# Splitting dt, B and C of a Mamba chunk together, and spreading C from two f32r parts

**Profile.** The page is one execution under the profiler, slowest core; times in us unless marked ns, Lnnn a source line. Parts: engine busy times, 40 slices in busy tenths (PEclk is TensorE's granted clock), DMA queues, the critical chain, the costliest instruction groups (busy, mean ns, idle before and its releaser), DMA issues. The chain is left out here.

```text
span 2996.6 us, 29444 instructions
## 1 busy us (share of the span) xinstructions
PE 2848.0 (95%) x9840; PEld 1759.4 (59%) x9913; DVE 2602.5 (87%) x2406; ACT 1846.1 (62%) x2488; POOL 899.2 (30%) x455
## 2 busy tenths in 40 slices
PE   8999999999999999999999999999999999999731
PEld 7788878878878886444444444444444444444520
DVE  7888888888888884059999999999999999999998
ACT  6888888888888884145555545455555454555543
POOL 5100000000000002025445455554454554544454
PEclk9999999999999999999999999999999999999955
DMA  9999999999999999788888888888888889888511
GB/s 340 355 360 362 368 365 359 369 366 358 368 371 361 361 361 328 282 298 296 295 296 286 291 290 291 308 293 294 297 287 292 291 290 308 293 296 273 174 57 37
DMA packets 232253, 911.43 MB, mean 304 GB/s; under 512 B 22051, under 2 KB 84453, under 8 KB 231589
## 3 DMA queue, kind: packets, MB, share of 16 engines
q1 hardware_dynamic: 206612, 825.81, 76.3%
q10 hardware_dynamic: 24704, 82.57, 8.8%
q0 software_dynamic: 784, 1.17, 0.1%
HBM read 898.58 MB, written 10.88 MB: 304 GB/s over the span
## 5 line engine op out<-in xcount | busy, mean ns | idle before, releaser
L1094 PE MATMUL acc<-adjb,node_h 128*128 128x512 f32 (+1 forms) x3120 | 1357.9, 584 | 2.4 <-DVE weighted L953 0.6
L870 DVE TENSOR_TENSOR adj_lo<-adjb,adj_hi 128x1536 fp32r<-128x1536 f32 (+1 forms) x520 | 889.9, 1729 | 183.7 <-ACT adj_hi L577 180.1
L1094 PEld LDWEIGHTS acc<-adjb,node_h 128*128 128x128 f32 x3120 | 591.3, 191 | 676.0 <-issue 661.3
L474 POOL TENSOR_TENSOR ysum<-ysum,weighted 128x1024 f32<-128x1024 f32 (+1 forms) x320 | 737.6, 2305 | 763.4 <-DVE weighted L953 510.8
L577 ACT ACTIVATE adj_hi<-adjb 128x1536 fp32r<-128x1536 f32 (+1 forms) x520 | 745.7, 1451 | 186.8 <-PE acc L1087 113.1
L938 DVE TENSOR_TENSOR_SCAN hist<-decay,state,drive 128x512 f32<-128x512 f32 (+1 forms) x640 | 766.5, 1239 | 1.6 <-ACT decay L635 0.4
L635 ACT ACTIVATE decay<-dt,Aneg_c 128x512 f32<-128x512 f32 (+1 forms) x640 | 419.7, 703 | 332.4 <-DVE hist L938 259.7
L1085 PE MATMUL acc<-adj_hi,item_lo 128*128 128x512 f32 (+1 forms) x1560 | 613.6, 393 | 4.6 <-DVE adj_lo L870 4.5
L1086 PE MATMUL acc<-adj_lo,item_hi 128*128 128x512 f32 (+1 forms) x1560 | 611.0, 392 | 0.0
L1087 PE MATMUL acc<-adj_hi,item_hi 128*128 128x512 f32 (+1 forms) x1560 | 601.3, 385 | 0.0
L922 DVE TENSOR_TENSOR drive<-dtu,b_rep 128x1024 f32<-128x1024 f32 (+1 forms) x320 | 388.4, 1214 | 34.6 <-DVE hist L938 0.9
(11 more groups left out here) (138 smaller groups left out, 1790.5 us busy)
## 6 DMA issues: line engine op xcount, KB each, us to landing
adjb<-in_adj_main SPq DMA_DIRECT2D x988, 768.0 KB, 6.0
b_rep<-b_dram ACTq DMA_DIRECT2D x152, 512.0 KB, 5.5
adjb<-in_adj_last SPq DMA_DIRECT2D x52, 408.0 KB, 4.5
x_in<-in_x SPq DMA_DIRECT2D x19, 256.0 KB, 6.7
x_dram<-x_s SPq DMA_DIRECT2D x19, 256.0 KB, 6.6
x_in<-x_dram SPq DMA_DIRECT2D x19, 256.0 KB, 4.9
out_rows<-x_in SPq DMA_DIRECT2D x19, 256.0 KB, 7.0
node_h<-in_featT SPq DMA_DIRECT2D x3, 1280.0 KB, 8.7
```

Of the source, the lines that this page charges most:

```text
L474: nc.gpsimd.tensor_tensor(y, y, weighted[m % 2][:, :, 0:w], ALU.add).then_inc(summed, 1)
L870: nc.vector.tensor_tensor(adj_lo[:, slot, :, 0:w], adjb[:, slot, :, 0:w], adj_hi[:, k % SPLIT, :, 0:w].bitcast(F32), ALU.subtract).then_in ...
L1094: ins = nc.tensor.matmul(acc[par][:, 0:w], node_h[:, cols], adjb[:, slot, j, 0:w], start=(t == 0), stop=False)
```

**Timings so far.**

| what | before |
|---|---|
| time, median of 3 runs | 2999.17 us (2998.27 to 2999.58) |
| the profiled execution's own time, and its span | 2998.36 us, 2996.6 us |
| busy over the span: PE, DVE, ACT, POOL | 95%, 87%, 62%, 30% |
| 2000 to 2080 us of the span: PE, DVE, ACT, POOL busy | 79.43, 77.54, 43.39, 39.89 us |
| 2880 to 2996 us: PE, DVE busy | 29.62, 104.95 us |
| starts of the dt part L743, 20 of them | 1277.4 to 2902.7 us |

**Computes.**

```python
# layer 0: x = x + relu(adj @ (item_feat @ W_item.T + b_item) + user part)
# layer 1: x = x + mamba(layernorm(relu(adj @ h @ gcn_w + gcn_b)))
u = silu(conv(h @ w_in[:, :256]) + conv_b)
dbc = u @ w_xp                                  # 8 columns dt, 16 B, 16 C
dt = softplus(dbc[:, :8] @ w_dt + b_dt)
dA = exp(dt[:, :, None] * A[None])              # 256 channels x 16 states
dBu = dt[:, :, None] * B[:, None, :] * u[:, :, None]
# scan over the nodes: hst = dA*hst + dBu;  y = hst @ C
y = (y + u * D_skip) * silu(z)
out = y @ w_out
```

**Modification.** Before, the parts were made as follows: ScalarE scaled 32 rows by a sign (L743), copied B (L748), rounded all rows to bf16 (L751), and rounded the rest again (L753); VectorE made the f32r dt parts (L1009), the rest (L1013) and the third bf16 part (L1017). After, the rows stand twice, on partitions 0 to 63 and 64 to 127. ScalarE copies B and rounds all 128 rows to f32r; VectorE subtracts the rounded from the exact on the upper 64 rows. The dt product and the C product both read this one tile of 128 rows; for dt the weights are zero on the rows that aren't dt's. The weights of the C product were a bf16 tile of 128 x 128 for each state; they are now one f32r column per state, read 128 times with step zero.

```diff
-FRONT_DVE = ["scaled", "norm_lo", "dt_pair", "bc_rest", "bc_low", "dt_sum", "dt", "dtu"]
-LAST_FRONT = {5: "norm_lo", 10: "bc_low", 13: "dt_sum", 14: "dtu"}
+FRONT_DVE = ["scaled", "norm_lo", "dbc_lo", "dt_sum", "dt", "dtu"]
+LAST_FRONT = {5: "norm_lo", 13: "dt_sum", 14: "dtu"}
...
-        w_dt_pair = place("layer1", "w_dt_pair", [4 * RANK, DI], F32R)
+        w_dt_pair = place("layer1", "w_dt_pair", [P, DI], F32R)
...
-        pick = place("layer1", "pick", [P, NS, P], BF16)
+        pick_raw = place("layer1", "pick_raw", [P, NS])
+        pick = place("layer1", "pick", [P, NS], F32R)
...
@@ scalar, n == 9
                         act.wait_ge(front_pe, pe_at(f, "dbc"))
-                        nc.scalar.activation(rest_s[0:4 * RANK, 0:w].bitcast(F32R), misc[0][0:4 * RANK, 0:w],
-                                             ACT.Identity, scale=dt_rule_c[:, 1:2]).then_inc(front_act, 1)
                         if f >= 1:
                             act.wait_ge(b_stored, f * 16)
-                        nc.scalar.activation(rest_s[32:64, 0:w], misc[0][32:64, 0:w], ACT.Copy).then_inc(front_act, 1)
+                        nc.scalar.activation(b_s[32:64, 0:w], misc[0][32:64, 0:w], ACT.Copy).then_inc(front_act, 1)
                         if f >= 2:
                             act.wait_ge(c_spread, (f - 1) * NS)
-                        nc.scalar.activation(parts[par][:, 0:w], misc[0][:, 0:w], ACT.Copy).then_inc(front_act, 1)
-                        act.wait_ge(front_dve, dve_at(f, "bc_rest"))
-                        nc.scalar.activation(parts[par][64:128, 0:w], rest_s[64:128, 0:w],
-                                             ACT.Copy).then_inc(front_act, 1)
+                        nc.scalar.activation(dbc_parts[par][:, 0:w], misc[0][:, 0:w], ACT.Copy).then_inc(front_act, 1)
                         store_b(f)
@@ vector, n == 9 and 10
-                        dve.wait_ge(front_act, act_at(f, "bc_hi"))
-                        nc.vector.scalar_tensor_tensor(out=dt_pair[:, 0:w], in0=misc[0][0:4 * RANK, 0:w],
-                                                       scalar=dt_rule_c[:, 0:1], in1=rest_s[0:4 * RANK, 0:w],
-                                                       op0=ALU.mult, op1=ALU.add).then_inc(front_dve, 1)
-                        nc.vector.tensor_tensor(rest_s[64:128, 0:w], misc[0][64:128, 0:w], parts[par][64:128, 0:w],
-                                                ALU.subtract).then_inc(front_dve, 1)
-                    if n == 10:
-                        dve.wait_ge(front_act, act_at(f, "bc_mid"))
-                        nc.vector.tensor_tensor(parts[par][96:128, 0:w], rest_s[96:128, 0:w], parts[par][96:128, 0:w],
+                        dve.wait_ge(front_act, act_at(f, "dbc_hi"))
+                        nc.vector.tensor_tensor(dbc_parts[par][64:128, 0:w], misc[0][64:128, 0:w],
+                                                dbc_parts[par][64:128, 0:w].bitcast(F32),
                                                 ALU.subtract).then_inc(front_dve, 1)
@@ tensor, spread_c
-                nc.tensor.matmul(c_all[m % 2][:, 0:w], pick[:, m, :], parts[par][:, 0:w], start=True,
+                nc.tensor.matmul(c_all[m % 2][:, 0:w], pick[:, m:m + 1].broadcast_to([P, P]), dbc_parts[par][:, 0:w], start=True,
                                  stop=True).then_inc(c_spread, 1)
@@ tensor, n == 10
-                            pe.wait_ge(front_dve, dve_at(f, "dt_pair"))
+                            pe.wait_ge(front_dve, dve_at(f, "dbc_lo"))
                             for h in range(HALF):
-                                if h == 1:
-                                    pe.wait_ge(front_dve, dve_at(f, "bc_rest"))
                                 nc.tensor.matmul(misc[1 - h][:, 0:w], w_dt_pair[:, h * P:(h + 1) * P],
-                                                 dt_pair[:, 0:w], start=True, stop=True).then_inc(front_pe, 1)
+                                                 dbc_parts[par][:, 0:w], start=True, stop=True).then_inc(front_pe, 1)
```

More of the change, by code:

```diff
@@ L38 @@
 FRONT_ACT = ["h", "square", "lnvar", "rstd", "norm", "tail_hi", "tail_lo", "norm_hi", "u0", "u1",
-             "skip0", "skip1", "dt_signed", "b_rows", "bc_hi", "bc_mid", "raw0", "abs0", "raw1", "abs1", "dexp", "one_e", "dln", "w_less_1",
+             "skip0", "skip1", "b_rows", "dbc_hi", "raw0", "abs0", "raw1", "abs1", "dexp", "one_e", "dln", "w_less_1",
              "gate0", "gate1"]
-FRONT_DVE = ["scaled", "norm_lo", "dt_pair", "bc_rest", "bc_low", "dt_sum", "dt", "dtu"]
-LAST_FRONT = {5: "norm_lo", 10: "bc_low", 13: "dt_sum", 14: "dtu"}
+FRONT_DVE = ["scaled", "norm_lo", "dbc_lo", "dt_sum", "dt", "dtu"]
+LAST_FRONT = {5: "norm_lo", 13: "dt_sum", 14: "dtu"}
 FRONT_PE = ["gcn", "centre", "var", "xc0", "xc1", "dbc", "dt0", "dt1", "z0", "z1"]
@@ L101, in gnn_mamba @@
         eps_c = both("eps_c", [P, 1])
-        dt_rule_c = both("dt_rule_c", [4 * RANK, 4])
+        dt_rule_c = both("dt_rule_c", [P, 2])
         gcn_b_c = both("gcn_b_c", [P, 1])
@@ L163, in gnn_mamba @@
         norm_lo = place("layer1", "norm_lo", [P, PAST + CW], F32R)
-        parts = [place("layer1", f"parts{k}", [P, CW], BF16) for k in range(2)]
-        rest_s = place("layer1", "rest_s", [P, CW])
-        dt_pair = place("layer1", "dt_pair", [4 * RANK, CW], F32R)
+        dbc_parts = [place("layer1", f"dbc_parts{k}", [P, CW], F32R) for k in range(2)]
+        b_s = place("layer1", "b_s", [P, CW])
         x1_in = place("layer1", "x1_in", [P, CW])[:, :].rearrange("p (r d) -> p r d", d=D)
@@ L175, in gnn_mamba @@
         w_conv_raw = u[1][:, :, :].rearrange("p h w -> p (h w)").rearrange("p (k d) -> p k d", k=TAPS)
-        w_dt_raw = decay[1][0:4 * RANK, 0, 0:DI]
-        dt_signed_w = decay[1][0:4 * RANK, 1, 0:DI]
+        w_dt_raw = decay[1][:, 0, 0:DI]
+        dt_signed_w = decay[1][:, 1, 0:DI]
         def bank(name):
@@ L209, in gnn_mamba @@
         pick_ready = sem("pick_ready")
+        pick_rounded = sem("pick_rounded")
         acc_full = sem("acc_full")
@@ L454, in late_weights @@
                 nc.gpsimd.tensor_tensor(centre_w[:, :], ident[:, :], mean_w[:, :], ALU.subtract).then_inc(late_consts, 1)
[L455 to L458, removed]
+                for k in (0, 64):
+                    for j in (k, k + RANK):
+                        pool.dma_start(w_xp_s[:, :, j:j + RANK], xp[:, :, 0:RANK]).then_inc(late_weights_in, 16)
+                    pool.dma_start(w_xp_s[:, :, k + 32:k + 64], xp[:, :, RANK:RANK + 2 * NS]
                                    ).then_inc(late_weights_in, 16)
@@ L501, in one_round @@
                     late_weights()
-                    nc.gpsimd.memset(pick[:, :, :], 0.0).then_inc(pick_cleared, 1)
-                    for k in range(3):
+                    nc.gpsimd.memset(pick_raw[:, :], 0.0).then_inc(pick_cleared, 1)
+                    for k in range(2):
                         pool.wait_ge(pick_cleared, k + 1)
-                        nc.gpsimd.affine_select(out=pick[:, :, :], in_=pick[:, :, :], compare_op=ALU.not_equal,
-                                                fill=1.0, base=-32 * (k + 1) - NS, pattern=[[-1, NS], [0, P]],
-                                                channel_multiplier=1).then_inc(pick_cleared if k < 2 else pick_ready, 1)
+                        nc.gpsimd.affine_select(out=pick_raw[:, :], in_=pick_raw[:, :], compare_op=ALU.not_equal,
+                                                fill=1.0, base=-64 * k - 32 - NS, pattern=[[-1, NS]],
+                                                channel_multiplier=1).then_inc(pick_cleared if k < 1 else pick_ready, 1)
                 for n in range(STEPS):
@@ L644, in store_b @@
                 w = width(c)
-                nc.scalar.dma_start(b_dram[c % 2, :, 0:w], rest_s[32:32 + NS, 0:w]).then_inc(b_stored, 16)
+                nc.scalar.dma_start(b_dram[c % 2, :, 0:w], b_s[32:32 + NS, 0:w]).then_inc(b_stored, 16)
             def load_b(c, m):
@@ L674, in one_round @@
                     node_rows(NC - 1)
-                    act.wait_ge(late_weights_in, 16 * 12)
+                    act.wait_ge(late_weights_in, 16 * 11)
                     nc.scalar.activation(w_z_hi[:, :], w_in_raw[:, DI:], ACT.Copy).then_inc(weights_hi, 1)
                     nc.scalar.activation(dt_signed_w, w_dt_raw, ACT.Identity,
-                                         scale=dt_rule_c[:, 3:4]).then_inc(weights_hi, 1)
+                                         scale=dt_rule_c[:, 1:2]).then_inc(weights_hi, 1)
                     act.wait_ge(w_conv_ready, 1)
                     nc.scalar.activation(w_conv_hi[:, :, :], w_conv_raw, ACT.Copy).then_inc(weights_hi, 1)
+                    act.wait_ge(pick_ready, 1)
+                    nc.scalar.activation(pick[:, :], pick_raw[:, :], ACT.Copy).then_inc(pick_rounded, 1)
                     return
@@ L965, in one_round @@
                     dve.wait_ge(x1_stored, (NC + 1) * 16)
-                    dve.wait_ge(late_weights_in, 16 * 12)
```

(18 more changed lines are left out.)

**Outcome.** New time over old: 0.995, so faster.

The changed kernel takes 2984.36 us (median of 5 runs, 2983.88 to 2985.35) against 2999.01 us for the kernel before: 14.65 us less, a ratio of 0.995 with a 95% interval of 0.994 to 0.9961. The profiled execution's span went from 2996.6 to 2982.4 us, 14.2 us less.

The account below looks back on a forecast made before the run. VectorE was taken to set the pace until TensorE becomes the bound after 1.2 us a round. Savings of 14 us over 18 rounds and about 1.5 us in the last front gave 2984 us, from 2974 to 2996.

Parts of the forecast that it names:

- That VectorE set the pace before: Layer 1 rounds: VectorE, busy 77.54 of 80 us with idle gaps mostly under 0.1 us, sets the pace.
- That VectorE saves 1.9 us a round: Layer 1 round: three VectorE operations out, one back, saves 1.43 us, plus 0.1 for two gaps and 0.4 of waiting.
- 0.4 us of waiting for ScalarE: First removed VectorE operation: its 0.4 us wait goes too, as ScalarE has one operation less ahead.
- That TensorE becomes the bound and cuts the gain off: Layer 1 rounds: TensorE becomes the bound after 1.2 us, while VectorE would allow 83.6 us a round.
- the two engines lose something more by waiting for each other at every state: Layer 1 rounds: some of the 1.2 us is lost to mutual waits, leaving 0.7 to 0.9 us a round.
- TensorE's slack of about 1.4 us a round and its floor of 84.3 us: C product's waits for the weighting: some 17 us in 1000 is slack; floor about 85.5 - 1.4 + 0.2 us.
- 0.7 to 0.9 us in each of 18 rounds and 1.5 us at the end: Layer 1: 14 us over 18 rounds, plus about 1.5 us in the last front, where TensorE is free.
- The average round of 85.5 us: Layer 1: the round length the prediction took, and from which it worked out TensorE's floor.
- 0.2 us a round for the C product in f32r: TensorE: each C product in f32r instead of bf16 adds 0.01 us, 0.2 per round.
- The feared way to a slower kernel: Unhidden step-zero f32r load adds 0.2 us per C product: 87.3 us a round, about 3033 us; slower by over 0.2%: 0.08.

**Why the prediction was right, and where it was not.**

The main cause: in layer 1 VectorE set the pace with 85.97 us a round. The change leaves it with two operations less, 1.5 us, but after 0.6 us TensorE sets the pace at 85.36 us. The rest turns into waiting: VectorE's wait for ScalarE's rounded rows, behind TensorE's dt, B and C product, grew from 0.4 to 1.15 us a round. The proof is in four runs. With 0.92 us of TensorE's work left out of each round, the changed kernel went from 2984.4 to 2969.2 us and the kernel before stayed (2998.5 beside 2999.4 us). With the third bf16 part (L1017) alone left out of VectorE's work, the kernel before went to 2987.4 us and rounds of 85.42 us; with the rest (L1013) left out as well, to 2985.3 us and the same 85.42 us.

- **That VectorE set the pace before.** Right. It was read from VectorE's gaps of under 0.1 us and from TensorE's waits for the weighting; leaving out 0.92 us of TensorE's products a round brought 0.9 us in 2999 and left the steady rounds as they were.
- **That VectorE saves 1.9 us a round: 1.5 us of operations and gaps, and 0.4 us of waiting for ScalarE.** The 1.5 us are right: in the two late rounds in which TensorE has time to spare the round shrank by 1.6 and 1.5 us. The 0.4 us were saved nowhere: in the steady rounds the wait grew to 1.15 us, and at the two last splits there was none to save. A steady round shows only 0.6 us of the saving. At step 9 the removed operation was replaced by a wait (3.11 and 3.12 us from weighting to scan), at step 10 the removed one counted (1.96 to 1.13 us), and 0.2 us of that went again at step 12.
- **That TensorE becomes the bound and cuts the gain off.** Right: with 0.92 us of products left out of each round the changed kernel's rounds fell to 84.44 us. Putting ScalarE's rounding ahead of its other copy, 0.6 us sooner for VectorE, left the time at 2984.7 us, so the wait is what TensorE's round leaves over and not a chain of latencies. That the two engines lose something more by waiting for each other at every state, as was expected, does not show: the steady round stands at TensorE's floor.
- **TensorE's slack of about 1.4 us a round and its floor of 84.3 us.** This is the step that failed. The slack was 0.55 us (85.97 less 85.42 with VectorE relieved), the floor 85.36 us. The 1.4 us came from the waits of the weight load of the C product, with 0.24 us taken off each. But a load runs ahead of its product, and while it waits the previous products still keep the array busy: a load that waited 1.19 us stood before a product that started 0.52 us late. The distances between starts had the right number, 3.96 us at the one place in a round where the C product waits and 3.44 us where it does not. The matmul row came near it too, 993.04 us busy of 1000 or 0.60 us of idle time a round, but in part by luck. The kernel with the third bf16 part left out is at TensorE's floor and its row still shows 2.49 us of idle time in 1000, 0.21 us a round, in part where a C product has no record (140 recorded for 187 loads). And a recorded duration reaches into the next product and covers part of a wait. The Trainium skill, in "Perfetto Trace Analysis", section "Identifying the Most-Contended Engine", says that matmul busy time is not a good measure of how close TensorE is to its roofline, and that its headroom is to be judged by the share of its peak arithmetic and by the busy share of the weight loads. The first was not worked out here. On the second this case's trace does not agree: the weight loads were busy 48% before and 50% after, and do not show that TensorE had 0.55 us a round to spare before and nothing after.
- **0.7 to 0.9 us in each of 18 rounds and 1.5 us at the end.** Both terms were off and made up for each other, so that the total of 15.5 us came close to the measured 14.65 is in part luck. Sixteen steady rounds gave 10.4 us in all, 0.62 us in most; the three last stretches gave 1.6, 1.5 and 0.8 us, 3.9 together. The average round of 85.5 us, from which the floor was worked out, had mixed the steady rounds of 85.97 us with shorter ones at both ends.
- **0.2 us a round for the C product in f32r.** About right: 4.53 us for a step with it and 4.51 us with bf16, some 0.3 us in 16 steps. Left out was that the dt product gives more back: with weights of 32 rows its step took 5.36 us and with 128 rows 4.98 us.
- **The feared way to a slower kernel, a load with step zero that isn't hidden.** It did not come: read with step one instead, the C product left the kernel at 2985.0 us and 85.36 us a round.

**What to carry to other kernels.**

Where two engines both nearly fill a round, an operation taken off the first is worth only the slack of the second, so read that slack before adding up savings. Read it from the distances between starts around the product that waits (here 0.52 us, 0.55 measured) rather than from the waits of weight loads, which run ahead (1.4 us). Take the round from a stretch in which all rounds are alike, and count the first and last ones by themselves: here three late stretches gave 3.9 of 14.2 us. If VectorE were to be relieved further in this kernel, nothing should come of it in the steady rounds; the next microsecond has to come off TensorE.

**What was not expected of the hardware.**

- Two f32r products with weights of 32 rows, between products of 128 rows, cost TensorE 0.38 us more than two with weights of 128 rows, zero on all rows that aren't dt's: 5.36 and 4.98 us for the step. The Trainium skill, in "TensorE: Matmul & The Clock Gate", section "LDWEIGHTS (loading the stationary operand)", says that a weight load of 32 rows takes as long as one of 128. The recorded loads agree (medians of 182 ns before and 190 ns after); the difference lies in the distances around them. The old products start 0.31 us behind the C product and the next block of `adj` 0.66 us behind them; in the changed kernel that second distance is 0.46 us. That the number of rows is the reason is read from the traces; no run changed it alone.
- Reading the f32r weights of the C product with step zero is free here (85.36 us a round, and the same with step one), and a product's recorded duration can double (0.38 to 0.79 us) while the distance between starts grows by 0.02 us.
